# Edge counts with eight one-hot slots, addressed by register, the source one-hots in another buffer

**Profile.** How to read it: one execution, slowest core, us unless ns; L and a number is a source line. 1 busy time by engine, 2 the same in 40 slices (tenths; PEclk the granted TensorE clock), 3 DMA queues, 4 the chain that set the end, 5 groups by cost and what they waited for, 6 DMA issues and landing times.

```text
span 1066.4 us, 15030 instructions
## 1 busy us (share of the span) xinstructions
PE 894.1 (84%) x4351; PEld 604.9 (57%) x4364; DVE 456.0 (43%) x921; ACT 325.7 (31%) x803; POOL 304.1 (29%) x406
## 2 busy tenths in 40 slices
PE   3699998998996889679999898459999999999930
PEld 2233335776762448338777687237676776676620
DVE  3767777135559113823585233931111111111127
ACT  2567765045232210130353401112222222222223
POOL 1400000000213444500000001234555555555437
PEclk9699998999988796689999999568999999999975
DMA  9200000000064587300001003045878888887742
GB/s 281 105 1 0 1 1 1 0 2 0 2 246 188 184 296 216 132 4 36 2 1 40 1 1 102 2 170 190 291 267 290 278 280 281 286 278 271 246 175 82
DMA packets 56807, 139.41 MB, mean 131 GB/s; under 512 B 13289, under 2 KB 14137, under 8 KB 56769
## 3 DMA queue, kind: packets, MB, share of 16 engines
q1 hardware_dynamic: 45632, 126.29, 33.3%
q0 software_dynamic: 11136, 12.62, 5.0%
HBM read 129.68 MB, written 24.38 MB: 144 GB/s over the span
## 4 chain that ended last, share of the span: by engine, by line
PE 56%; DVE 13%; issue 11%; DMA 7%; POOL 7%; ACT 3%; POOLq 1%; SPq 1%; DVEq 1%; ACTq 0%
PE PS L810 13%; PE PS L1125 4%; PE PS L840 4%; PE PS L779 4%; PE PS L1142 4%; DMA XN<-tok_scratch,icur 3%; PE PS L1158 3%; POOL chosen_scratch L484 3%; PE PS L903 3%; PE PS L1007 2%; PE PS L892 2%; PE PS L893 2%; POOL XN L474 2%; DVE B L1369 2%; PE PS L922 2%
## 5 line engine op out<-in xcount | busy, mean ns | idle before, releaser
L1125 PEld LDWEIGHTS PS<-XN,later 128*128 128x128 f32 x1152 | 148.6, 200 | 41.4 <-issue 22.7
L1560 DVE COPY B<-PS 80x512 f32<-80x512 f32 x72 | 49.5, 687 | 264.5 <-PE PS L1142 264.5
L1125 PE MATMUL PS<-XN,later 128*128 128x80 f32 x1152 | 148.0, 283 | 2.6 <-ACT XN L711 1.6
L417 POOL TENSOR_TENSOR X<-X,BC 128x512 f32<-128x512 f32 x32 | 44.0, 1394 | 352.4 <-DMA BC<-in_L_ffn_beta_dram 202.7
L1142 PE MATMUL PS<-later,XN 128*80 128x512 f32 x288 | 136.0, 595 | 0.0
L719 ACT ACTIVATE XN<-PS,cols_sm 128x80 f32<-128x80 f32 x144 | 39.2, 323 | 238.6 <-PE PS L1125 238.6
L779 PE MATMUL PS<-ident,XN 80*128 80x80 f32 (+1 forms) x400 | 68.1, 298 | 34.2 <-DMA XN<-tok_scratch,icur 17.1
L484 POOL DMA_INDIRECT chosen_scratch<-B,iout x72 | 68.2, 947 | 82.4 <-POOL iout L480 39.7
L474 POOL DMA_INDIRECT XN<-tok_scratch,icur x72 | 71.0, 986 | 66.1 <-POOL icur L471 60.8
L1369 DVE TENSOR_SCALAR B<-iota_h,edge_c 128x1024 bf16<-128x1024 f16 x156 | 67.8, 484 | 34.5 <-PE PS L893 27.0
L779 PEld LDWEIGHTS PS<-ident,XN 80*128 80x128 f32 (+1 forms) x400 | 57.8, 206 | 43.2 <-issue 34.4
(11 more groups left out here) (305 smaller groups left out, 1607.8 us busy)
## 6 DMA issues: line engine op xcount, KB each, us to landing
later<-in_L_ffn_W_dram SPq DMA_DIRECT2D x144, 512.0 KB, 4.6
later<-in_L_ffn_w_dram SPq DMA_DIRECT2D x20, 512.0 KB, 8.4
W<-in_L_ffn_w_dram SPq DMA_DIRECT2D x12, 512.0 KB, 10.5
CT<-chosen_scratch SPq DMA_DIRECT2D x8, 512.0 KB, 8.0
W<-in_L_mix_w_qkv_dram SPq DMA_DIRECT2D x3, 1024.0 KB, 11.7
X<-in_x_dram SPq DMA_DIRECT2D x4, 512.0 KB, 5.5
acc_scratch<-zero_f SPq DMA_DIRECT2D x1, 2048.0 KB, 10.1
tok_scratch<-XN SPq DMA_DIRECT2D x1, 2048.0 KB, 8.4
```

Of the source, the lines that this page charges most:

```text
L417: pool.tensor_tensor(X[:, m, :], X[:, m, :], BC[:, row, :], ALU.add).then_inc(S(f"x_biased{n}"), 1)
L1125: ins = pe.matmul(PS[:, 2 + b, j * n:(j + 1) * n], EW1[u][:, k, j:HID:HJ], gt[b][:, k, :], start=(k == 0), stop=(k == K - 1), skip_group_c ...
L1560: dve.tensor_copy(Y1[u], PS[0:C, 4 + u % 2, :]).then_inc(S("ey_done1"), 1)
```

**Old kernel.**

- median of 3 runs: 1070.69 us (1068.79 to 1074.11)
- profiled execution: 1068.85 us
- its span: 1066.4 us
- granted TensorE clock, mean: 0.908 of full speed
- busy: TensorE matmul, weight load, VectorE, ScalarE, GpSimd: 894.1, 604.9, 456.0, 325.7, 304.1 us
- first and last matmul of L893 start at: 42.6 and 161.7 us
- granted clock, 40 to 60 us and 60 to 160 us: 0.83 and 1.00

**Task.**

```
# layer 0
adj = zeros((n, n)).at[rows, cols].set(1.0)   # edges and self loops
deg = adj.sum(axis=1)
norm = deg**-0.5 * adj * deg**-0.5
h = x @ W.T + b
return norm @ h
# layer 1
sums   = segment_sum(beta[dst], src)
counts = segment_sum(ones, src)
```

**Change tried.** Eight slots in place of four: even visits use slots 0 to 3 and odd visits slots 4 to 7, chosen at run time from the loop's register v. `onehot_free` starts at four pairs. The source one-hots take 16 KB in each partition and move to the buffer of the normalized rows (XN), which the transposes of layer 0 have read by then; VectorE waits for these transposes before the first visit. The products and their order are the same.

```diff
-        onehot_s = B1[:, 0:2048].bitcast(BF16).rearrange("p (j n) -> p j n", j=4)
-        onehot_d = B1[:, 2048:2304].bitcast(BF16).rearrange("p (j n) -> p j n", j=4)
+        onehot_s = XNf.bitcast(BF16).rearrange("p (j n) -> p j n", j=8)
+        onehot_d = B1[:, 0:512].bitcast(BF16).rearrange("p (j n) -> p j n", j=8)
@@ ScalarE
                         pair = slice(2 * h, 2 + h)
+                        slots = ds((v & 1) * 4 + 2 * h, 2 - h)
...
-                        act.activation(onehot_d[:, pair, :], away[:, pair, :], ACT.Relu, bias=onescol[:, 0:1],
+                        act.activation(onehot_d[:, slots, :], away[:, pair, :], ACT.Relu, bias=onescol[:, 0:1],
@@ TensorE
-            pe.nop().then_inc(S("onehot_free"), 2)
+            pe.nop().then_inc(S("onehot_free"), 4)
...
-                        pe.matmul(banks[0], onehot_d[:, j, :], onehot_s[:, j, 0:512], start=False, stop=False)
-                        ins = pe.matmul(banks[1], onehot_d[:, j, :], onehot_s[:, j, 512:1024], start=False, stop=False)
+                        slot = ds((v & 1) * 4 + j, 1)
+                        targets = onehot_d[:, slot, :].rearrange("p a n -> p (a n)")
+                        pe.matmul(banks[0], targets, onehot_s[:, slot, 0:512].rearrange("p a n -> p (a n)"),
+                                  start=False, stop=False)
+                        ins = pe.matmul(banks[1], targets, onehot_s[:, slot, 512:1024].rearrange("p a n -> p (a n)"),
+                                        start=False, stop=False)
@@ VectorE
+            dve.wait_ge(*count("xT_ready0", T))
...
-                        ins = dve.tensor_scalar(onehot_s[:, j, :], iota_h[:, :], edge_c[:, 0, ds(group * 4 + j, 1)],
+                        ins = dve.tensor_scalar(onehot_s[:, ds((v & 1) * 4 + j, 1), :], iota_h[:, :], edge_c[:, 0, ds(group * 4 + j, 1)],
                                                 None, ALU.is_equal)
                         if j == 3:
-                            ins = dve.tensor_scalar(onehot_d[:, j, :], iota_h[:, m * P:(m + 1) * P],
+                            ins = dve.tensor_scalar(onehot_d[:, ds((v & 1) * 4 + j, 1), :], iota_h[:, m * P:(m + 1) * P],
```

**Predicted.** The prediction took the slot handover between VectorE, ScalarE and TensorE to bound the edge-count stage. A gain of 12 us less 6 us for register addresses gave 6 us off, 1065 us, range 1056 to 1084.

**After the run.** New time over old: 0.9917, so faster.

| | before | with the change |
|---|---|---|
| median, 19 executions each | 1067.19 us (1063.25 to 1074.11) | 1059.66 us (1052.34 to 1067.69) |
| ratio | 1 | 0.9917, 95% interval 0.9892 to 0.9942 |
| profiled execution, its span | 1068.85, 1066.4 us | 1052.34, 1050.6 us |
| stage: first to last weight load of a one-hot | 42.2 to 161.5, 119.3 us | 42.1 to 150.1, 108.0 us |
| granted clock, 60 to 163 us | 1.00 | 0.97 |

The kernel is faster by 0.8 per cent: 8.9 us by the ratio, with an interval of 6.2 to 11.5 us (the two medians alone differ by 7.5 us). The edge-count stage is shorter by 11.4 us (from unrounded starts). The profiled execution of the changed kernel was the fastest of its 19, so its difference in span, 15.8 us, is not the difference to explain. The clock of the stage is no worse: the 0.97 comes from a stretch of half clock behind its end, 157.6 to 164.5 us.

What follows compares the result with a forecast made beforehand.

Steps and rivals of the forecast that it cites:

- What bounds the stage: Edge-count stage, about 121 us: TensorE waits for slots that VectorE and ScalarE cannot yet write; visits 2.31 us apart, matmuls 1.7.
- What there is to gain: Edge-count stage: TensorE's own work, waits removed, is 109 us against 121 now, so at most about 12 us to gain.
- What register addresses give back: TensorE's one-hot matmuls: register addresses make each 0.24 us against 0.22, over 312 matmuls 6 us given back.
- my strongest way to the other side: TensorE's queue: three register operations per matmul, visit 2.4 us, stage 136 us, time 1085 us; slower by over 0.5%: 0.27.
- VectorE's pace: VectorE writing source one-hots in the edge-count stage: roughly 2.05 us a visit, just keeping up with a visit of lead more.
- What came through to the end: Behind the edge-count stage: everything shifts with it, so the sum of 6 us off reaches the kernel's time.

**Why the prediction was right.**

The change made the kernel faster by 8.9 us (interval 6.2 to 11.5), to 1059.66 us; I had said 6 us off, 1065 us, with a range of 1056 to 1084. The main cause of the outcome is the lead: with two visits of slots free ahead in place of one, VectorE and ScalarE fill slots while TensorE is away for 4.8 us at the end of a block (3.43 of them the projection), and TensorE then finds them ready. "The stage" is the stretch from the first to the last weight load of the one-hot matmuls, 119.3 us before and 108.0 us after. With everything of the change kept and only the lead put back to one visit, the stage took 134.1 us in place of 108.0 and the kernel 1082.18 us, slower than before the change. With the kernel before and only the new place of the source one-hots the ratio was 1.0.

**What bounds the stage.** I read that TensorE stands between visits (one turn of the loop over groups of 512 edges, eight matmuls) for slots that VectorE and ScalarE could not yet write. That held. Before, visits started 2.2 to 2.4 us apart; after, the first two distances of a block are 1.73 us, the pace of eight matmuls at 0.22 us.

**What there is to gain.** I put it at 12 us (109 us of TensorE's work against 121 us). It was mis-sized: with the lead and with TensorE reading at fixed addresses the stage took 102.1 us against 119.3, a gain of 17.3 (from unrounded times). The slips are in the sum: I counted the 4.8 us at the end of a block eight times, while the stretch from the first to the last one-hot has it only seven times; I gave 4 us to the half clock at the start, where with fixed addresses the first block took only 1.5 us more than a later block of four visits (13.2 against 11.7 us); and against that I set 121 us where the stage measured 119.3.

**What register addresses give back.** I estimated 6 us. At a lead of two visits they cost 5.9 us of stage on TensorE (108.0 with them, 102.1 without). The size was right, the mechanism was not, so that the size came out is luck: I had spread 0.02 us over 312 matmuls. In fact TensorE's queue needs 2.40 us for a visit, the very number of my strongest way to the other side (three register operations for each matmul), which would have ended at 1085 us. The stage does not take that pace throughout, because the queue works ahead: in one block of the changed kernel it begins on the next block's first visit at 82.87 us, while the array is busy with the projection until 86.1 us, and has one and a half visits behind it when the array starts the first at 86.81 us. The first two distances of a block are then 1.73 us, the third 1.86, and only the last is 2.40. The Trainium skill, "Advanced Engine Details and Errata", section "Sequencer and Instruction Queues", says that the sequencer reads engine instructions and pushes them into a queue, where each waits for its semaphore and resources, and gives TensorE's queue a depth of 64. The trace agrees with the first (register instructions of a visit from 82.87 us, its first matmul at 86.81 us); no run here shows the depth.

**Where the register operations made it slower.** With everything of the change and a lead of one visit the queue could not work ahead, since it stopped at the wait for each pair: in one visit VectorE's pair was reported at 101.29 us and the queue's first register instruction for it started at 101.32 us. Visits took 2.72 us and the kernel 15.6 us more than the kernel before, by the medians. With a lead of one and a half visits gain and cost cancelled (ratio 1.0019).

**VectorE's pace.** I had it at 2.05 us a visit. The timeline of the changed kernel, VectorE's last write of two visits and ScalarE's first of two:

```profile
89.45 0.21 ACT L559 ACTIVATE B<-edge_c 128x3 f32 x1 [0.16 <-ACT B L572]
...
89.87 0.25 DVE L1378 TENSOR_SCALAR B<-iota_h,edge_c 128x128 f16 x1
...
91.55 0.20 ACT L559 ACTIVATE B<-edge_c 128x3 f32 x1 [0.15 <-ACT B L572]
91.75 0.25 DVE L1378 TENSOR_SCALAR B<-iota_h,edge_c 128x128 f16 x1
```

VectorE takes 1.88 us with all its register operations, ScalarE 2.10. Neither is the limit of the matmuls once there are two visits of lead: with TensorE at fixed addresses visits were 1.73 us apart.

**What came through to the end.** I had said that after the stage everything shifts with it. 11.4 us of stage and 8.9 us of time (interval up to 11.5) agree within the measurement. A second set of executions gave a ratio of 0.9893 (0.9834 to 0.9953). In the profile of the kernel before and the first of the changed kernel, whose granted clock changed at the same distances there within 0.6 us, the matmuls of the next 265 us come at the same distance behind the stage within 0.4 us: so far nothing is given back. But the rest of the kernel varied by 10 us between two profiles of the same changed kernel. Most of it is 6.5 us over a stretch at half clock, 221.7 to 235.4 us, that one has and the other has not, and 3.5 us in one VectorE addition that starts during a cast of GpSimd in one (4.13 us) and behind it in the other (0.64 us). So whether some 2 us are given back late in the kernel stays open.

The sum in all: 12 - 6 = 6 us was said, 17.3 - 5.9 = 11.4 us of stage was measured. The gain from the lead was sized too low by some 5 us; the 6 us of the forecast lie just under the interval of the measured gain (6.2 to 11.5 us).

**What to carry to other kernels.**

When two engines hand over slots and the reader goes away now and then for longer than one turn, the slots should cover that absence: here the second visit of lead was worth 26.1 us of stage (134.1 against 108.0 us), and 21.6 us where TensorE read at fixed addresses (123.7 against 102.1 us). Addresses formed from registers are paid in the queue of the engine that uses them; they are cheaper while that queue has something to hide behind (5.9 us on TensorE) than when the handover is a tight ring (10.3 us on TensorE, and 4.4 us more that I put to the writers). Add the lead and the registers in one sum, and count the ends of blocks only as often as the measured stretch holds them.

**What was not expected of the hardware.**

- The branch at the end of a turn mostly takes 208 ns in TensorE's queue when it goes back, 76 ns when it falls through, and 50 to 73 ns, mostly 56, in VectorE's queue. The Trainium skill, "Advanced Engine Details and Errata", section "Control Flow Timing", gives a compare-and-branch about 108 ns. This trace differs (76 and 208 ns on TensorE, 56 on VectorE), and the measurement decides.
- A register address costs more than one instruction on TensorE: 79 + 32 ns before the first matmul of a pair and 46 ns before the second, and with the issue of weight loads and matmuls four such pairs and a branch make 2.40 us.
- The stage is steady (108.0 and 108.5 us in two executions) where the 900 us behind it are not (900.5 and 910.6 us).
- One addition of VectorE on 128x512 took 0.64, 4.13 and 5.54 us in three profiles. In the last two it started while GpSimd was casting and ended 0.55 us after the last cast; in the first the casts were over. No run changed this alone.
